# Attention and top-2 experts: moving the copy of v out of PSUM from VectorE to ScalarE

## The edit

The two copies of v from `m_bank` to `v_aug` (one for each half of the strips, 128 partitions x 256 elements each) leave VectorE's list, where they stood behind the maxima of step 12, and go into ScalarE's list at the head of step 12, ahead of the exponentials of that step. The waits ahead of them and the count that releases the bank are the same.

```diff
--- before.py
+++ after.py
@@ -94,7 +94,6 @@
     (8, BEHIND): (("out", -2),),
     (10, BEFORE): (("ranks", None),),
     (11, BEFORE): (("stats", -2), ("moments", -2),),
-    (12, BEHIND): (("v", 0),),
     (15, BEHIND): (("cut1", 0), ("gate", -2),),
 }
 
@@ -107,6 +106,7 @@
     8: (("turn", -2),),
     9: (("keep0", -1), ("part1", 1),),
     10: (("max0", 0),),
+    12: (("v", 0),),
     13: (("norm", -2),),
     15: (("xturn", -2),),
 }
@@ -875,6 +875,14 @@
                 elif name == "part1":
                     act.wait_ge(rest_made, b + 1)
                     act.activation(part[1][:], rest, ACT.Copy).then_inc(part2_made, 1)
+                elif name == "v":
+                    act.wait_ge(m_ready, count)
+                    if t.steady or t.c + k >= 2:
+                        act.wait_ge(c_ready, NG * (b - 1))
+                    heads = m_bank[:].rearrange("p (n r j d) -> p n r j d", r=2, j=GROUP, d=HD)
+                    for r in range(2):
+                        copy = act.activation(v_aug[t.parity(k)][:, :, r, :, r * SHARED:r * SHARED + HD], heads[:, :, r, :, :], ACT.Copy)
+                    copy.then_inc(m_taken, 1)
                 elif name in ("keep0", "keep1"):
                     keep_context(t, k, 2 * int(name[-1]) + 1)
                 elif name == "norm":
@@ -1018,14 +1026,6 @@
                 elif name == "ranks":
                     dve.wait_ge(m_ready, count)
                     routing.vector(dve, 0, 11, m_bank, m_taken, count)
-                elif name == "v":
-                    dve.wait_ge(m_ready, count)
-                    if t.steady or t.c + k >= 2:
-                        dve.wait_ge(c_ready, NG * (b - 1))
-                    heads = m_bank[:].rearrange("p (n r j d) -> p n r j d", r=2, j=GROUP, d=HD)
-                    for r in range(2):
-                        copy = nc.vector.tensor_copy(v_aug[t.parity(k)][:, :, r, :, r * SHARED:r * SHARED + HD], heads[:, :, r, :, :])
-                    copy.then_inc(m_taken, 1)
                 elif name[:3] == "ctx":
                     n = int(name[-1])
                     dve.wait_ge(m_ready, count)
```

## The computation

```python
q, k, v = (split_heads(x @ W + b) for W, b in ((Wq, bq), (Wk, bk), (Wv, bv)))
scores = where(causal, einsum('bhqd,bhkd->bhqk', q, k) / sqrt(8), -10000.0)
ctx = einsum('bhqk,bhkd->bhqd', softmax(scores), v)       # joined over the heads
x = layernorm(x + ctx @ Wo + bo)
probs = softmax(x @ gate_w + gate_b); top_w, top_idx = top_k(probs, 2)
h = silu(einsum('td,edf->tef', x, w1)) * einsum('td,edf->tef', x, w3)
out_e = einsum('tef,efd->ted', h, w2)
x = layernorm(x + weighted_sum_of_top_2(out_e))
```

## Where the time went without the edit

| what | before |
|---|---|
| time, median of 3 runs | 1181.49 us (1179.75 to 1182.5) |
| the profiled execution: its time, its span | 1189.56 us, 1187.5 us |
| PE, PEld busy | 1004.0 us (85%), 713.3 us (60%) |
| VectorE (DVE) busy | 848.0 us (71%) |
| ScalarE (ACT) busy | 698.7 us (59%) |
| GpSimd (POOL) busy | 533.5 us (45%) |
| 200 to 500 us (steady attention): PE, DVE, ACT busy | 272.46, 253.13, 233.81 us of 300 |
| 500 to 640 us (attention with routing): PE, DVE, ACT busy | 108.96, 113.49, 77.96 us of 140 |
| granted TensorE clock, the same two stretches | 1.00, 0.84 of full speed |

### Profiler output for the unedited kernel

How to read it: one execution, slowest core, us unless ns; L and a number is a source line. 1 busy time by engine, 2 the same in 40 slices (tenths; PEclk the granted TensorE clock), 3 DMA queues, 4 the chain that set the end, 5 groups by cost and what they waited for, 6 DMA issues and landing times. The chain is left out here.

```text
span 1187.5 us, 33720 instructions
## 1 busy us (share of the span) xinstructions
PE 1004.0 (85%) x10838; PEld 713.3 (60%) x10961; DVE 848.0 (71%) x2718; ACT 698.7 (59%) x1452; POOL 533.5 (45%) x548
## 2 busy tenths in 40 slices
PE   2878988999889999866988943999999999999960
PEld 1445555555555555533555532799999999988850
DVE  5778888888888888898767143855555555798736
ACT  1177777777787777754666442555555556555530
POOL 1134444434444444425788672466643333344422
PEclk9989999999999999987889555999999999999995
DMA  4923332233432233304144241122221111344224
GB/s 108 356 77 95 101 109 73 67 92 101 110 89 70 81 102 101 103 17 113 50 120 121 106 126 41 50 71 71 71 57 49 45 49 47 107 138 121 75 71 124
DMA packets 103327, 109.08 MB, mean 92 GB/s; under 512 B 15441, under 2 KB 84305, under 8 KB 103217
## 3 DMA queue, kind: packets, MB, share of 16 engines
q1 hardware_dynamic: 93616, 88.86, 26.3%
q0 software_dynamic: 8640, 17.97, 4.6%
q10 hardware_dynamic: 960, 0.79, 0.2%
HBM read 58.25 MB, written 44.33 MB: 86 GB/s over the span
## 5 line engine op out<-in xcount | busy, mean ns | idle before, releaser
L849 ACT ACTIVATE probs<-t_bank 128x512 f32<-128x512 f32 x256 | 153.0, 597 | 163.2 <-PE t_bank L706 109.1
L963 DVE TENSOR_REDUCE partial_max<-s_bank 128x4 f32<-128x512 f32 x256 | 176.5, 689 | 99.4 <-PE s_bank L712 97.7
L1345 POOL DMA_INDIRECT y_rows<-y_out,y_row x142 | 138.6, 976 | 195.2 <-ACT y_out L1468 187.7
L629 POOL TENSOR_SCALAR_AFFINE_SELECT probs<-probs 128x1024 f32<-128x1024 f32 x128 | 139.5, 1095 | 181.3 <-ACT probs L849 180.7
L706 PE MATMUL t_bank<-arena 51*128 51x128 bf16 (+2 forms) x1792 | 211.0, 252 | 0.4 <-ACT probs L849 0.2
L768 PE MATMUL c_bank<-probs,v_aug 128*32 128x128 f32 (+2 forms) x3584 | 192.9, 343 | 5.0 <-POOL probs L629 4.9
L971 DVE TENSOR_REDUCE partial_max<-s_bank 128x4 f32<-128x512 f32 x256 | 174.3, 681 | 0.0
L1519 PEld LDWEIGHTS y_bank<-arena,h_t 128*128 128x128 f32 x1136 | 147.4, 191 | 17.8 <-issue 6.4
L1468 ACT ACTIVATE y_out<-y_bank,y_weight 128x128 f32<-128x128 f32 x142 | 52.2, 367 | 173.1 <-PE y_bank L1519 169.5
L852 ACT ACTIVATE probs<-t_bank 128x512 f32<-128x512 f32 x256 | 152.6, 596 | 0.0
L1519 PE MATMUL y_bank<-arena,h_t 128*128 x1136 | 150.6, 275 | 2.3 <-ACT h_t L1474 1.5
(11 more groups left out here) (167 smaller groups left out, 1795.3 us busy)
## 6 DMA issues: line engine op xcount, KB each, us to landing
parts<-part SPq DMA_DIRECT2D x96, 128.0 KB, 2.4
arena<-parts SPq DMA_DIRECT2D x128, 96.0 KB
x_in<-x_slots SPq DMA_DIRECT2D x142, 66.0 KB
x_slots<-probs SPq DMA_DIRECT2D x16, 528.0 KB, 6.1
arena<-parts SPq DMA_DIRECT2D x128, 64.0 KB
picks<-y_rows SPq DMA_DIRECT2D x32, 256.0 KB
x_t<-in_x_t SPq DMA_DIRECT2D x16, 256.0 KB, 2.9
arena<-parts SPq DMA_DIRECT2D x128, 32.0 KB
```

Source lines behind the costliest of these rows:

```text
L629: pool.affine_select(out=blocks, in_=blocks, compare_op=ALU.is_ge, fill=0.0, base=0, pattern=[[0, PAIR * NT], [1, P]], channel_multiplier= ...
L849: act.activation(diagonal, t_bank[0][:], ACT.Exp, scale=SCALE).then_inc(t_taken[0], 1)
L963: nc.vector.tensor_reduce(partial_max[:, half, at, DIAG_CELL::CELLS], s_bank[0][:].rearrange("p (n c) -> p n c", n=NT), AX.X, ALU.max).the ...
L1345: pool.indirect_dma_start(out=y_rows, out_offset=bass.IndirectOffsetOnAxis(ap=y_row[:, t.block(-3):t.block(-3) + 1], axis=0), in_=y_out[t. ...
```

## Forecast, written ahead of the run

TensorE was taken to set the pace in steady attention turns. ScalarE's cost of +0.7 us and late VectorE turns' -1.5 us gave about -0.8 us: 1180.7 us, no measurable change, range 1177.5 to 1185.0.

## Measured

The kernel needs nearly the same time, 0.39% less.

The changed kernel takes 1177.6 us (median of 10 runs, 1176.55 to 1180.54) against 1181.51 us before: a ratio of 0.9961, with a 95% interval of 0.9946 to 0.9976. It is faster by 0.24 to 0.54%, where 0.07% was forecast.

What follows compares the result with a forecast made beforehand.

Steps and rivals of the forecast that it cites:

- ScalarE's stretch: Before step 12's first exponential: the two v copies, about 0.66 us, just fill ScalarE's free 0.67 us behind the v products.
- The start-up of the wait: On ScalarE at the v copies: may add 0.05 to 0.1 us, which reaches TensorE through the normalisation.
- The cost of 0.7 us: ScalarE's copies delay TensorE by 0 to 0.1 us in each of 14 turns with a normalisation, about 0.7 us in all.
- VectorE's earlier release: Steady turns: TensorE's step 13 transposes start behind the normalisation, not the v copies, so releasing them earlier on VectorE gains nothing.
- The second turn: TensorE waits 0.67 us there for maxima behind VectorE's copies; counted among about three late turns, at most 0.67 us each.
- The turn with routing: VectorE runs copies, routing and next maxima without a gap; counted among about three late turns, at most 0.67 us each.
- some three late turns: Turns where VectorE is late and its lost copy time counts: 3 x 0.67 = 2.0 us at most, put at 1.5 us.
- The strongest way to the other side: ScalarE's copies without overlap, 0.9 us or more, delay TensorE 0.25 us or more in 14 turns: about 1185 us; slower 0.22.

## Afterwards

### Why the prediction was wrong in size

**The main cause.** The forecast was 1180.7 us, a gain of 0.8 us; the measured gain is 3.9. It hangs on VectorE's time in one turn, the one with the routing arithmetic. With ScalarE copying in this turn alone the kernel took 1177.94 us against 1181.10; with ScalarE copying in every turn but this one, 1181.79; with ScalarE copying everywhere and 0.6 us of other work on VectorE in the place of the copies in this turn, 1181.21. VectorE is late there and TensorE waits for its maxima. In the trace of before, the copies held VectorE for 0.66 us and pushed the short instructions behind them onto GpSimd's work: the first was 0.23 us longer, and the write of the weight offsets took 1.62 us instead of 0.20, ending with GpSimd's select (an instruction of 1.11 us). Together the maxima of the next step came 2.31 us later, counted from the last maxima ahead of the copies, than they do now.

**What the clock adds isn't shown for a median execution.** In the profiled execution of before, TensorE then stayed at 1.2 GHz for about 13 us, against about 3 after, and that turn took 47.37 us instead of 40.42. But that execution took 1189.56 us, 8 us above the median, and the 6.95 us are more than the whole gain of the medians. No execution of the kernel before was profiled at its median.

**ScalarE's stretch: right.** The forecast was a pair of 0.66 us in a gap of 0.67 us, with up to 0.1 us a turn beyond it. The pair took 0.66 us, the exponential started as they ended, and TensorE's transposes behind the normalisation started 4.58 us after the v products, before and after. The start-up of the wait, put at 0.05 to 0.1 us without a row, was 0.03 us here (the v products end at 274.26 and the copies start at 274.29). The cost of 0.7 us was not paid: the ten steady turns take 362.64 us before (128.15 to 490.79) and 362.67 after (128.16 to 490.83).

**VectorE's earlier release brings nothing in steady turns: right.** The forecast was that the next products in the shared bank wait for the normalisation and not for the copies. They still do (0.22 us of TensorE's idle time, 0.21 before), and with ScalarE copying in the 15 turns other than the one with routing there was no gain (1181.79 us against 1181.10).

**The second turn: right in kind.** It was counted with up to 0.67 us, TensorE's wait there. From its v products to those of the next turn it took 34.96 us before and 34.61 after, so 0.35 us were gained. All nine traces agree: 34.96 or 34.97 us in the four in which VectorE copies in that turn, 34.60 or 34.61 in the five in which ScalarE does. The start of the next turn alone hides it (128.15 us before, 128.16 after), since the first turn, which took 38.87 to 39.92 us in the nine traces, was 0.51 us longer in the execution after.

**The turn with routing: the term that was mis-sized.** The sum gave about 1.5 us to some three late turns, each at the copies' own 0.67 us at most. The routing turn alone was worth 3.16 us, by the kernel in which only that turn's copies moved (1177.94 us against 1181.10; by the interval of the ratio, 0.8 to 4.6 us). On VectorE the block from the last maxima ahead of the copies to the next maxima measured 4.86 us before and 2.55 after: 2.31 us, before anything that the clock adds. The standstill could be read in the trace of before: the row of the write showed 1.62 us for 95 numbers in one partition, with GpSimd's select ending at the same moment. The forecast stopped at the row of the copies and took the rows behind them as fixed.

The Trainium skill, page "SBUF — State Buffer", section "Who interferes with whom", states that VectorE and GpSimd share a pair of ports as an exclusive lock, that tensor_scalar can take it, and that tensor_reduce never contends. The trace of before agrees as far as it goes: the write, a tensor_scalar, ends at 557.29, with the select at 557.23, and the maxima, a tensor_reduce, take 0.67 us beside GpSimd's next instructions. But in the changed kernel a tensor_scalar ran in 0.26 us though it began 0.04 us behind the start of a GpSimd DMA instruction (552.47 to 553.67), so when in its record a GpSimd instruction holds VectorE up is not shown. The section also has an instruction with two SBUF inputs contend only with a GpSimd instruction that reads SBUF; when the write was given that form it still took 1.67 us and ended with the select, though it began 0.47 us before the select's record does, while a GpSimd DMA instruction was on record (555.90 to 556.94).

**The strongest way to the other side** (ScalarE's copies without overlap, 0.9 us or more) did not come: 0.66 us for the two.

**What stays open.** How much of the 3.9 us is owed to the write's standstill and how much to the copies' own 0.66 us, and by which path they reach the total. With the copies left on VectorE and the write taken out of that turn, the turn took 39.90 us, as short as with the change, but the kernel took 1182.09 us against 1180.07. In that execution the drain of the attention (from the last turn's v products to the experts' first transpose) took 94.41 us, against 90.42 with the change, and TensorE's granted clock from 640 to 730 us was 0.54, against 0.62. With the copies on ScalarE, 0.6 us of other work and no write, the kernel took 1178.04 us against 1180.07, but the interval of that ratio reaches 1. In the two profiled executions of before and after, the drain differs too, by 5.12 us (95.54 and 90.42). Why the clock rises later in one kernel than in another that does the same work there was not found.

### What to carry to other kernels

Price work that is taken from a late engine with the rows behind it, not by its own length: here an instruction of 0.20 us took 1.62 when it fell on another engine's work, and a shift of 0.6 us decided whether it did. One turn that differs from the rest can hold all of a gain that looks like a steady one, so look first for the turn where the engine is late, and test it by making the change in that turn alone. A gain of a fraction of a per cent has to be timed over several runs, since executions of one kernel differ by several us (1178.93 to 1191.45 us for the kernel before on one chip), and the one that was profiled has to be placed among them before its stretches are taken for the gain.

### What the runs showed of the hardware that was not expected

The write of 95 offsets in one partition took 0.20 us where it met only the end of a GpSimd instruction, and 1.62 to 1.86 us when it fell on them, in both forms that were tried; each time it ended within 0.12 us of GpSimd's select.

Beside the changed kernel's turn of 40.42 us, a delay of about 2.3 us on VectorE came with a turn 2.55 us longer in the execution in which TensorE's clock soon rose again (42.97 us), and 6.95 us longer in one in which it stayed at 1.2 GHz for about 13 us (47.37 us).

Two ScalarE copies of 256 columns from PSUM, written in runs of 8 elements, took 0.66 us together; VectorE took 0.75 us for the same.
